# Attention stage: probability tiles turned in pairs at the end of every second slot

## The chip, the cores and the metric

One Trainium2 chip, of which the kernel uses one core. The metric is the device time of one launch in microseconds; lower is better. Three runs of the kernel before gave 4405.1, 4406.39 and 4410.22 us; the median is 4406.39 us.

## What is computed

The reference normalises `x` (4 sequences of 1024 tokens, 512 features), runs causal attention on it and a mixture of experts on it, and returns `x + attention * silu(experts)`. The part that matters here is the attention, cut to its core:

```python
q = (x @ Wq).reshape(B, S, 16, 128)      # 16 heads, rotary tables and a scale applied after
k = (x @ Wk).reshape(B, S, 4, 128)       # 4 heads of keys and values, each serves 4 query heads
v = (x @ Wv).reshape(B, S, 4, 128)
...
scores = jnp.where(causal, einsum('bhqd,bhkd->bhqk', q, k) / scale, -inf)
attn = softmax(scores, axis=-1)
out = einsum('bhqk,bhkd->bhqd', attn, v)
return out.reshape(B, S, 2048) @ Wo
```

All of it is float32. The kernel makes each float32 product from three matmuls on a high and a low part (`fp32r`): high by high, high by low, low by high.

## The kernel before

The kernel has three stages: routing, experts (to about 2130 us of the profiled span) and attention (the rest). The change is in `stage_attention` alone.

**Tiling.** There are 16 rounds, one for each pair of sequence and key/value head, and 8 steps in a round, one for each tile of 128 query tokens. Step `(it, i)` has in hand three query tiles at once: the probabilities of the tile before it, `(pit, pi)`, are turned and multiplied with the values; its own scores are finished; the next tile's q, k, v are projected; and the output projection `wo_part` of the tile two before runs. A tile `i` sees `i + 1` tiles of keys, so the step after it has `i + 1` probability tiles to treat: `tiles` is 1 to 7 in steps 1 to 7, and 8 in step 0.

**Turn, keep and use.** A probability tile (128 queries by 128 keys, for four heads) goes through four groups of instructions. `turn` (L1298) is four transposes on TensorE into one of two PSUM buffers, `a_ppt`. ScalarE's `keep_p` (L1417) copies the buffer to `a_pth`, rounded; VectorE's `keep_p` (L1525) subtracts to get the low part `a_ptl`. `use` (L1310) is three matmuls of 512 columns with the value tiles into `a_po`. `a_pth` and `a_ptl` have two places each, and so has `a_ppt`. Hence three waits: a turn of tile `k` waits for the subtraction of tile `k - 2` (`p_lo`); ScalarE's copy of tile `k` waits for the use of tile `k - 2` (`p_used`) and for its turn; the use of tile `k` waits for the subtraction of tile `k`.

**Slots.** The order on TensorE is written out by `slot_plan`. It shares the other work of a step over `tiles - 1` slots by cost: `q0` to `q3` (`q_part`, L1234, three matmuls of 512 columns each), `kv` (L1249, twelve of 256), `s2` and `s3` (`scores`, L1284 and its mask matmul L1287), `w0` and `w1` (`wo_part`, L1327). Turns 0 and 1 come ahead of slot 0. Then each slot `k` runs its pieces, then use `k`, then turn `k + 2`. After the slots come `turn_qk` (L1260, L1265: q and k turned, through the same two PSUM buffers), `w2`, `w3`, the last use, and scores 0 and 1 of the next tile.

With all pieces present the plan is:

```
step 0 (8 tiles): q0 q1 q2 | q3 | - | kv | s2 s3 | w0 | w1
step 4 (4 tiles): q0 q1 q2 q3 | s2 kv | s3 w0 w1
step 5 (5 tiles): q0 q1 q2 | q3 s2 | kv s3 | w0 w1
step 6 (6 tiles): q0 q1 q2 | q3 s2 | kv | s3 | w0 w1
step 7 (7 tiles): q0 q1 q2 | q3 | s2 | kv | s3 | w0 w1
```

ScalarE and VectorE walk the same slots in their own order. In a slot, ScalarE does the copy of v (`keep_v`), the copy of probability tile `k + 2`, then the exponentials of `s2`, `s3`; VectorE does `rope_q` (L1489, L1493) where `q3` is, `rope_k`, the maxima (L1513), then the subtraction of tile `k + 2`. In step 2 both also split the output weights and in step 6 the weights of the next round (L1430, L1549). `kv` of tiles 4 to 7 and 0 waits for `rope_q`, as both use one PSUM bank, and `wo_part` 0 waits for the rotations in that bank too. After the last slot VectorE finishes q and k (`a_qtl`, `a_ktl`, L1535), for which the next scores wait. GpSimd scales the probabilities (L1162), for which turn 0 of the next step waits, and adds the rotated halves of q and k (L1169, L1172).

Of the kernel before, what the change touches and what calls it, by code (L numbers as in the profile page):

```python
# [902 lines left out]
def slot_plan(i, val, cur, nx, wo):  # L903

    tiles = 0 if not val else (SEQ_TILES if i == 0 else i)
    slots = max(1, tiles - 1)
    pieces = []
    if nx:
        pieces += [(f"q{d}", 0.68) for d in range(DC)]
    wide = 0.17 * (i + 1) + 0.12  # L910
    early = KV_ASIDE[(i + 1) % SEQ_TILES]
    if nx and early:
        pieces.append(("kv", 1.4))
    if cur:
        pieces.append(("s2", wide))
    if nx and not early:
        pieces.append(("kv", 1.4))
    if cur:
        pieces.append(("s3", wide))
    if wo:  # L920
        pieces += [(f"w{h}", 0.68) for h in range(2)]
    whole = sum(c for _, c in pieces)
    head = min(whole, max(2.0, whole / slots))
    rest = (whole - head) / max(1, slots - 1)
    plan = [[] for _ in range(slots)]
    spent = 0.0
    for name, cost in pieces:
        middle = spent + cost / 2
        k = 0 if middle <= head or slots == 1 else 1 + int((middle - head) / max(rest, 1e-9))
        plan[min(k, slots - 1)].append(name)  # L930
        spent += cost
    return tiles, plan
# [6 lines left out]
def stage_attention(nc, x, wq, wk, wv, wo, tables, out, sc, early):  # L939
# [15 lines left out]
    with ExitStack() as ctx:  # L955
# [75 lines left out]
        def count(it, i):  # L1031

            return STEPS * it + i

        def after(it, i):
            return (it, i + 1) if i + 1 < STEPS else (it + 1, 0)

        def before(it, i):
            return (it, i - 1) if i else (it - 1, STEPS - 1)

        def begun(it, i, n=1):

            return not isinstance(it, int) or count(it, i) >= n
# [180 lines left out]
        def _(pe):  # L1224
            def q_part(it, i, d, m_free):
                if i == 0:
                    pe.wait_ge(qkv_lo, DC * it + d + 1)
                if d == 0:
                    pe.wait_ge(x_loaded[i], (it // KV_HEADS) * 32 + 32)
                    if m_free is not None:  # L1230
                        pe.wait_ge(acc_added, m_free)
                t = slice(i * P, (i + 1) * P)
                for n, (a, w) in enumerate(((xth, wh), (xth, wl), (xtl, wh))):
                    last = nc.tensor.matmul(p_m[:, :], a[:, d, t], w[:, d, 0:GROUP * HD],  # L1234
                                            start=(d == 0 and n == 0), stop=(d == DC - 1 and n == 2))
                if d == DC - 1:
                    last.then_inc(q_projected, 1)

            def kv(it, i):
                if KV_ASIDE[i]:  # L1240
                    if i == 1 and begun(it, 0):
                        pe.wait_ge(exped, 4 * count(it, 0))
                else:
                    pe.wait_ge(q_roped, count(it, i) + 1)
                dst = kv_bank(i)
                t = slice(i * P, (i + 1) * P)
                for d in range(DC):
                    for n, (a, w) in enumerate(((xth, wh), (xth, wl), (xtl, wh))):
                        last = nc.tensor.matmul(dst, a[:, d, t], w[:, d, GROUP * HD:QKV],  # L1249
                                                start=(d == 0 and n == 0), stop=(d == DC - 1 and n == 2))  # L1250
                last.then_inc(kv_projected, 1)
# [15 lines left out]
            def scores(it, i, h):  # L1267

                t4 = 4 * count(it, i)
                if h == 0:  # L1270
                    pe.wait_ge(qk_lo, 2 * count(it, i) + 2)
                if i == STEPS // 2 and h == 1:
                    pe.wait_ge(v_kept, count(it, i))
                    pe.wait_ge(k_roped, count(it, i))
                dst = p_s[h % 2]
                if h >= 2 or begun(it, i):
                    pe.wait_ge(exped, t4 + h - 1)
                width = (i + 1) * P
                for a in range(0, width, 512):
                    b = min(a + 512, width)  # L1280
                    diagonal = b == width
                    parts = ((qth, kth), (qth, ktl), (qtl, kth))
                    for n, (q, k) in enumerate(parts):
                        last = nc.tensor.matmul(dst[:, a:b], q[:, h, :], k[:, a:b],  # L1284
                                                start=(n == 0), stop=(n == 2 and not diagonal))
                    if diagonal:
                        last = nc.tensor.matmul(dst[:, b - P:b], ident_r[:, :], mask_r[:, :], start=False, stop=True)  # L1287
                last.then_inc(scored, 1)

            def turn(it, i, k):  # L1290

                r = turns[(i + 1) % STEPS] + k
                if k == 0:
                    pe.wait_ge(normed, 4 * count(it, i) + 4)
                if k >= 2:
                    pe.wait_ge(p_lo, KT * it + tri[i] + k - 1)
                for h in range(GROUP):
                    last = nc.tensor.transpose(p_pt[r % 2][:, h * P:(h + 1) * P], prob[i % 2][:, h, k * P:(k + 1) * P],  # L1298
                                               ident[:, :])
                last.then_inc(p_turned, 1)  # L1300

            def use(it, i, k):
                n = tri[i] + k
                if k == 0:
                    pe.wait_ge(v_split, count(it, i) + 1)
                    if begun(it, i):
                        pe.wait_ge(o_lo, count(it, i))
                pe.wait_ge(p_lo, KT * it + n + 1)
                for m, (v, p) in enumerate(((vh, pth), (vh, ptl), (vl, pth))):
                    last = nc.tensor.matmul(p_o[:, :], v[:, k, :], p[n % 2][:, :],  # L1310
                                            start=(k == 0 and m == 0), stop=(k == i and m == 2))
                last.then_inc(p_used, 1)
# [19 lines left out]
            def step(it, i, val=True, cur=True, nx=True, wo=True, c=None):  # L1332
                tiles, plan = slot_plan(i, val, cur, nx, wo)
                pit, pi = before(it, i)
                wit, wi = before(pit, pi)
                nit, ni = after(it, i)
                m_free = count(it, i) - 2 if wo and begun(it, i, 3) else None
                if val:
                    for k in range(min(2, tiles)):
                        turn(pit, pi, k)  # L1340
                for k, names in enumerate(plan):
                    for d in range(DC):
                        if f"q{d}" in names:
                            q_part(nit, ni, d, m_free)
                    if "kv" in names and KV_ASIDE[ni]:
                        kv(nit, ni)
                    if "s2" in names:
                        scores(it, i, 2)
                    if "kv" in names and not KV_ASIDE[ni]:
                        kv(nit, ni)  # L1350
                    if "s3" in names:
                        scores(it, i, 3)
                    for h in range(2):
                        if f"w{h}" in names:
                            wo_part(wit, wi, h, nx, ni)
                    if k < tiles - 1:
                        use(pit, pi, k)
                    if k + 2 < tiles:
                        turn(pit, pi, k + 2)
                if nx:  # L1360
                    done = KT * pit + tri[pi] if val else None
                    turn_qk(nit, ni, done + tiles - 1 if tiles >= 2 else None, done + tiles if val else None)
                if wo:
                    wo_part(wit, wi, 2, nx, ni)
                    wo_part(wit, wi, 3, nx, ni)
                if val:
                    use(pit, pi, tiles - 1)
                if nx:
                    scores(nit, ni, 0)
                    scores(nit, ni, 1)  # L1370
# [8 lines left out]
            scores(0, 0, 0)  # L1379
            scores(0, 0, 1)  # L1380
            rounds(pe, step)

        @block.scalar
# [283 lines left out]
```

## Time and profile before

| | |
|---|---|
| median of 3 runs | 4406.39 us |
| profiled execution | 4415.04 us, span from first to last instruction 4412.8 us |
| TensorE matmul busy | 4178.2 us (95%) |
| VectorE busy | 2436.8 us (55%) |
| ScalarE busy | 1885.0 us (43%) |
| GpSimd busy | 938.5 us (21%) |
| mean granted TensorE clock | 0.982 |
| turns, L1298 | 2304 transposes, 331.1 us busy |
| uses, L1310 | 1728 matmuls of 512 columns |

In a row of the timeline the first number is the start in us from the span's start and the second the duration. A matmul's duration is modelled and reaches beyond the start of the next one, so what a matmul takes of the queue is read from start to start. A row with x4 or x8 holds that many instructions, and its duration goes from the start of the first to the end of the last. Square brackets give idle time of the engine ahead of the row and what ended it.

### The profile page before, as it was taken

What the parts mean: (1) busy time and instruction counts of PE and PEld (TensorE: products, weight loads), DVE (VectorE), ACT (ScalarE), POOL (GpSimd) and SP (SyncE); (2) the same over time, 40 slices, a digit from 0 to 9 for tenths busy, and PEclk for the clock granted to TensorE, in tenths of its full rate; (3) what the DMA queues carried; (4) which work ended last, traced back from release to release, by engine and by line L of the source; (5) the groups of instructions that cost most, each with busy time, mean ns of one, the idle gap of its engine ahead of it and who ended that gap; (6) DMA issues with size and microseconds to landing.
All of it is one profiled execution on the core that took longest, in us unless ns stands there. A gap on an engine that the chain in (4) does not pass through costs nothing.

```text
span 4412.8 us, 65129 instructions
## 1 busy us (share of the span) xinstructions
PE 4178.2 (95%) x21938; PEld 3599.2 (82%) x21938; DVE 2436.8 (55%) x4352; ACT 1885.0 (43%) x3872; POOL 938.5 (21%) x1315
## 2 busy tenths in 40 slices
PE   5699999999999999999899998999989999899997
PEld 4588888888889999999788887888878888787885
DVE  6544444434344444444566666666666666666566
ACT  2333333333334444434344455444554444544444
POOL 5200000000000000000232343333433333323333
PEclk8799999999999999999999999999999999999999
DMA  7653333333334444444300022000130002200002
GB/s 255 203 172 117 116 110 115 116 112 114 109 105 155 137 144 140 152 145 140 89 25 10 24 67 87 11 24 24 55 99 11 24 14 65 82 27 25 16 21 66
DMA packets 302638, 388.31 MB, mean 88 GB/s; under 512 B 14096, under 2 KB 205584, under 8 KB 302480
## 3 DMA queue, kind: packets, MB, share of 16 engines
q1 hardware_dynamic: 282080, 331.02, 23.5%
q0 software_dynamic: 11520, 37.76, 3.0%
q10 hardware_dynamic: 8880, 17.56, 1.0%
q8 instruction: 82, 1.34, 0.1%
q14 instruction: 76, 0.62, 0.0%
HBM read 327.76 MB, written 58.53 MB: 88 GB/s over the span
## 4 chain that ended last, share of the span: by engine, by line
PE 41%; issue 4%; DVE 3%; ACT 2%; DMA 1%; POOL 0%; DVEq 0%; ACTq 0%; POOLq 0%; SPq 0%
PE a_ps L1284 9%; PE a_po L1310 8%; PE a_pm L1234 7%; PE a_pm L1327 6%; PE a_ppt L1298 5%; PE a_pm L1249 3%; PE a_ps L1249 1%; PE a_ppt L1260 1%; PE a_ps L1287 1%; ACT a_wh L1430 1%; DVE a_nmax L1513 1%; DMA a_yg<-expert_out,a_idx 1%; DVE a_wl L1549 0%; ACT a_prob L1407 0%; DVE a_ptl L1525 0%
## 5 line engine op out<-in xcount | busy, mean ns | idle before, releaser
L767 PE MATMUL e_up<-e_xth,e_up_hi 128*128 128x512 f32 (+1 forms) x2128 | 775.1, 364 | 4.6 <-DVE e_xtl L856 4.6
L767 PE MATMUL e_up<-e_xtl,e_up_hi 128*128 128x512 f32 (+1 forms) x2128 | 775.0, 364 | 0.0
L767 PE MATMUL e_up<-e_xth,e_up_lo 128*128 128x512 f32 (+1 forms) x2128 | 774.3, 364 | 0.0
L863 DVE TENSOR_TENSOR e_h<-e_up,e_gate 128x512 f32<-128x512 f32 (+1 forms) x266 | 167.1, 628 | 1085.3 <-ACT e_gate L815 1085.3
L815 ACT ACTIVATE e_gate<-e_up 128x512 f32<-128x512 f32 (+1 forms) x266 | 145.7, 548 | 1150.3 <-PE e_up L767 1150.3
L1162 POOL TENSOR_SCALAR a_prob<-a_prob,a_recip 128x896 f32<-128x896 f32 (+7 forms) x512 | 395.7, 785 | 972.9 <-DVE a_recip L1518 972.0
L1525 DVE TENSOR_TENSOR a_ptl<-a_ppt,a_pth 128x512 fp32r<-128x512 f32 x576 | 386.2, 686 | 330.2 <-ACT a_pth L1417 330.2
L1417 ACT ACTIVATE a_pth<-a_ppt 128x512 fp32r<-128x512 f32 x576 | 331.1, 596 | 530.8 <-PE a_ppt L1298 530.8
L1407 ACT ACTIVATE a_prob<-a_ps,a_nmax 128x896 f32<-128x896 f32 (+7 forms) x512 | 379.2, 742 | 294.6 <-DVE a_nmax L1513 294.5
L767 PEld LDWEIGHTS e_up<-e_xth,e_up_hi 128*128 128x128 f32 x2128 | 400.1, 188 | 54.0 <-issue 5.0
L767 PEld LDWEIGHTS e_up<-e_xth,e_up_lo 128*128 128x128 f32 x2128 | 400.0, 188 | 48.4
L767 PEld LDWEIGHTS e_up<-e_xtl,e_up_hi 128*128 128x128 f32 x2128 | 399.8, 188 | 43.8
L1513 DVE TENSOR_REDUCE a_nmax<-a_ps 128x1 f32<-128x896 f32 (+7 forms) x512 | 375.5, 751 | 43.2 <-PE a_ps L1287 37.0
L730 POOL COPY e_idx<-slots 128x4 int32 x20 | 4.0, 201 | 1786.0 <-PE e_up L754 1785.2
L779 PE MATMUL e_py<-e_down_hi,e_hth 128*128 128x512 f32 x938 | 367.9, 392 | 1.1
L779 PE MATMUL e_py<-e_down_hi,e_htl 128*128 128x512 f32 x938 | 367.7, 392 | 0.0
L779 PE MATMUL e_py<-e_down_lo,e_hth 128*128 128x512 f32 x938 | 367.1, 391 | 0.0
L1298 PE MATMUL a_ppt<-a_ident,a_prob 128*128 128x128 f32 x2304 | 331.1, 275 | 16.8 <-issue 15.1
L849 DVE TENSOR_TENSOR e_up_lo<-e_raw,e_up_hi 128x512 fp32r<-128x512 f32 x540 | 336.7, 685 | 11.6 <-ACT e_up_hi L801 11.4
L1284 PE MATMUL a_ps<-a_kth,a_qth 128*128 128x512 f32 (+3 forms) x768 | 282.8, 368 | 47.1 <-DVE a_ktl L1535 46.9
L1298 PEld LDWEIGHTS a_ppt<-a_ident,a_prob 128*128 128x128 f32 x2304 | 272.0, 141 | 65.2 <-issue 16.2
L801 ACT ACTIVATE e_up_hi<-e_raw 128x512 fp32r<-128x512 f32 x540 | 295.0, 622 | 17.4 <-DMA e_raw<-in_L_ffn_w 17.4
(245 smaller groups left out, 8520.7 us busy)
## 6 DMA issues: line engine op xcount, KB each, us to landing
e_raw<-in_L_ffn_w SPq DMA_DIRECT2D x405, 512.0 KB, 3.8
a_raw<-in_L_attn_Wq SPq DMA_DIRECT2D x16, 1024.0 KB, 5.2
a_raw<-in_L_attn_Wo SPq DMA_DIRECT2D x16, 1024.0 KB, 5.4
expert_out<-e_yo ACTq DMA_DIRECT2D x10, 1024.0 KB, 6.1
r_xin<-in_L_attn_x SPq DMA_DIRECT2D x8, 1024.0 KB, 7.6
xn_rows<-r_xn SPq DMA_DIRECT2D x8, 1024.0 KB, 5.1
xt_hi<-r_xth SPq DMA_DIRECT2D x8, 1024.0 KB, 12.8
xt_lo<-r_xtl SPq DMA_DIRECT2D x8, 1024.0 KB, 13.2
```

Source lines behind the costliest of these rows:

```text
L767: last = nc.tensor.matmul(p_up[m % 2][k][:, 0:n], ws[:, m % ROOM, k, d, :], xs[:, d, 0:n], start=(i == 0), stop=(i == 3 * DC - 1))
L779: last = nc.tensor.matmul(p_y[b][:, :], hs[m % 2][:, b * P:(b + 1) * P], ws[:, m % ROOM, :], start=(m == 0 and i == 0), stop=(m == MT - 1 ...
L849: nc.vector.tensor_tensor(place(up_lo, down_lo, k, m), halves(k, n), place(up_hi, down_hi, k, m).bitcast(F32), ALU.subtract).then_inc(lo_d ...
L1162: nc.gpsimd.tensor_scalar(a, a, recip[i % 2][:, h:h + 1], 1.0, ALU.mult, ALU.mult).then_inc(normed, 1)
L1234: last = nc.tensor.matmul(p_m[:, :], a[:, d, t], w[:, d, 0:GROUP * HD], start=(d == 0 and n == 0), stop=(d == DC - 1 and n == 2))
L1284: last = nc.tensor.matmul(dst[:, a:b], q[:, h, :], k[:, a:b], start=(n == 0), stop=(n == 2 and not diagonal))
L1298: last = nc.tensor.transpose(p_pt[r % 2][:, h * P:(h + 1) * P], prob[i % 2][:, h, k * P:(k + 1) * P], ident[:, :])
L1310: last = nc.tensor.matmul(p_o[:, :], v[:, k, :], p[n % 2][:, :], start=(k == 0 and m == 0), stop=(k == i and m == 2))
L1407: nc.scalar.activation(prob[i % 2][:, h, 0:n], p_s[h % 2][:, 0:n], ACT.Exp, bias=nmax[i % 2][:, h:h + 1], accum_out=total[i % 2][:, h:h + ...
L1417: nc.scalar.activation(pth[n % 2][:, :], p_pt[r % 2][:, :], ACT.Copy).then_inc(p_hi, 1)
L1513: nc.vector.tensor_reduce(nmax[i % 2][:, h:h + 1], p_s[h % 2][:, 0:(i + 1) * P], AX_X, ALU.max, negate=True).then_inc(maxed, 1)
L1525: nc.vector.tensor_tensor(ptl[n % 2][:, :], p_pt[r % 2][:, :], pth[n % 2][:, :].bitcast(F32), ALU.subtract).then_inc(p_lo, 1)
```

## The change

In TensorE's slot loop, the turn that stood at the end of each slot is now done for two tiles at the end of each even slot, and not at all in odd ones. Slot 0 ends with turns 2 and 3, slot 2 with turns 4 and 5, slot 4 with turns 6 and 7, as far as there are tiles. The uses, the other pieces, every wait, and the order of all other engines are unchanged.

```diff
                     if k < tiles - 1:
                         use(pit, pi, k)
-                    if k + 2 < tiles:
-                        turn(pit, pi, k + 2)
+                    if k % 2 == 0:
+                        for later in range(k + 2, min(k + 4, tiles)):
+                            turn(pit, pi, later)
                 if nx:
```

## Rows read from the trace of the kernel before

**Rows 1.** Busy time by window: us, PE, PEld, DVE, ACT, POOL, PEclk, DMA share, GB/s.
```profile
2500.00:3000.00 500.00, 474.94 (x2690) 404.73 (x2689) 327.44 (x593) 245.32 (x520) 171.56 (x256) 0.99 0.14 44
```

**Rows 2.** Waits of TensorE over the span: us in total, times, longest us.
```profile
PE a_ps L1284 <- DVE a_ktl L1535: 46.9, 36, 4.1
PE a_pm L1327 <- DVE a_rs L1493: 28.3, 31, 1.6
...
PE a_po L1310 <- DVE a_ptl L1525: 9.9, 15, 1.1
```

**Rows 3.** Timeline of TensorE, step 0 of round 5: start us, us, instruction.
```profile
2834.49 1.06 PE L1298 MATMUL a_ppt<-a_ident,a_prob 128*128 128x128 f32 x8
...
2838.16 0.60 PE L1298 MATMUL a_ppt<-a_ident,a_prob 128*128 128x128 f32 x4
2838.51 0.48 PE L1234 MATMUL a_pm<-a_wh,a_xth 128*128 128x512 f32 x1
2838.82 0.40 PE L1234 MATMUL a_pm<-a_wl,a_xth 128*128 128x512 f32 x1
...
2839.76 0.40 PE L1310 MATMUL a_po<-a_pth,a_vl 128*128 128x512 f32 x1
2839.99 0.60 PE L1298 MATMUL a_ppt<-a_ident,a_prob 128*128 128x128 f32 x4
...
2841.13 0.60 PE L1298 MATMUL a_ppt<-a_ident,a_prob 128*128 128x128 f32 x4
...
2843.48 0.40 PE L1310 MATMUL a_po<-a_pth,a_vl 128*128 128x512 f32 x1
...
2845.00 0.45 PE L1310 MATMUL a_po<-a_pth,a_vh 128*128 128x512 f32 x1
...
2851.82 0.39 PE L1310 MATMUL a_po<-a_pth,a_vl 128*128 128x512 f32 x1
```

**Rows 4.** Timeline of ScalarE in the same step.
```profile
2840.63 0.60 ACT L1417 ACTIVATE a_pth<-a_ppt 128x512 fp32r<-128x512 f32 x1 [1.24 <-PE a_ppt L1298]
...
2852.31 0.60 ACT L1423 ACTIVATE a_oth<-a_po 128x512 fp32r<-128x512 f32 x1 [1.49 <-PE a_po L1310]
```

**Rows 5.** Timeline of VectorE in the same step.
```profile
2840.63 0.68 DVE L1493 TENSOR_TENSOR a_rs<-a_pm,a_rot 128x512 f32<-128x512 f32 x1
```

**Rows 6.** Timeline of the last step 0, ScalarE, VectorE and TensorE.
```profile
4376.53 0.60 ACT L1417 ACTIVATE a_pth<-a_ppt 128x512 fp32r<-128x512 f32 x1 [2.14 <-PE a_ppt L1298]
...
4377.16 0.69 DVE L1525 TENSOR_TENSOR a_ptl<-a_ppt,a_pth 128x512 fp32r<-128x512 f32 x1 [1.65 <-ACT a_pth L1417]
...
4377.91 0.50 PE L1310 MATMUL a_po<-a_pth,a_vh 128*128 128x512 f32 x1 [0.34 <-DVE a_ptl L1525]
...
4378.24 0.39 PE L1310 MATMUL a_po<-a_ptl,a_vh 128*128 128x512 f32 x1
```

**Rows 7.** Timeline of TensorE: four transposes of q behind a wait.
```profile
2717.67 0.66 PE L1260 MATMUL a_ppt<-a_ident,a_qk 128*128 128x128 f32 x4 [2.46 <-POOL a_qk L1169]
```

**Rows 8.** Timeline of step 6, round 5: TensorE, VectorE, TensorE.
```profile
2939.28 0.22 PE L1287 MATMUL a_ps<-a_mask_r,a_ident_r 128*128 128x128 f32 x1
...
2940.48 1.08 DVE L1513 TENSOR_REDUCE a_nmax<-a_ps 128x1 f32<-128x896 f32 x1
...
2947.16 0.49 PE L1284 MATMUL a_ps<-a_kth,a_qth 128*128 128x512 f32 x1 [1.75 <-DVE a_ktl L1535]
```

**Rows 9.** Timeline of step 5, round 5: VectorE, TensorE.
```profile
2916.20 0.68 DVE L1493 TENSOR_TENSOR a_rs<-a_pm,a_rot 128x512 f32<-128x512 f32 x1
...
2917.06 0.36 PE L1249 MATMUL a_pm<-a_wh,a_xth 128*128 128x256 f32 x1
```

**Rows 10.** Timeline of TensorE, step 3 of a later round: `wo_part` 0.
```profile
3021.44 0.47 PE L1327 MATMUL a_pm<-a_woh,a_oth 128*128 128x512 f32 x1 [0.30 <-DVE a_rs L1493]
```

**Rows 11.** Timeline of TensorE after the longest kind of wait for issue.
```profile
2741.51 1.09 PE L1298 MATMUL a_ppt<-a_ident,a_prob 128*128 128x128 f32 x8 [2.69 <-issue]
...
2742.74 0.63 PE L1234 MATMUL a_pm<-a_wl,a_xth 128*128 128x512 f32 x1
```

## The prediction

> **What bounds the kernel now.** I read the windows first: in a 500 us stretch of the attention stage TensorE is busy 475 us at a granted clock of 0.99, VectorE 327 us, ScalarE 245 us and GpSimd 172 us [rows 1]. So TensorE's queue sets the end, and what an edit is worth is what it adds to or takes from the starts in that queue. Next the table of waits of TensorE [rows 2]: its two largest entries are 46.9 us for `scores` behind `a_ktl` and 28.3 us for `wo_part` behind `a_rs`; waits of `use` for VectorE's `a_ptl` are 9.9 us in 15 places, and no wait of `turn` for `a_ptl` stands there at all. Whether the change makes one is the question. For that I laid the instructions in time against the order that the code gives, step by step (the code's `step(it, i)`; I write T2 for the turn of probability tile 2, U1 for the use of tile 1). The fences show step i = 0 of round 5, with eight tiles [rows 3 to 5]; the other rounds (counted from 0) have the same spacings to about 0.02 us.
>
> **What moves.** By `slot_plan` and the new loop, the turns that move are T3, T5, T7 in step 0, T3 in steps 4 and 5, T3 and T5 in steps 6 and 7: nine in a round, 144 in the kernel's 16 rounds. Each goes up past the pieces of one odd slot and past one use. The order on ScalarE, VectorE, GpSimd and SP does not move, nor does any DMA. Steps 1 to 3 are untouched.
>
> **TensorE's own time.** A turn is four transposes. Row 2838.16 lasts 0.60 us for four, each some 0.27 long, so they start 0.11 apart; the next matmul starts 0.35 after the turn began, and it holds the queue 0.31 (2838.51 to 2838.82) where one after another matmul takes 0.23 [rows 3]. A turn between matmuls is therefore 0.35 + 0.08 = 0.44 us. Two in a row: the x8 row has 7 spacings in 1.06 - 0.27 = 0.79 us, 0.11 each, and the following matmul pays the 0.08 once [rows 3]. Eight spacings, 0.87 us, against twice 0.44: the join drops one slow start (0.08) but turns one 0.03 spacing into a full 0.11. The saving rounds to nothing, and a moved turn is worth 0.44 us of shift and no more. In an odd slot every piece starts 0.44 us later than before; from the end of its use on, everything is where it was.
>
> **The wait that appears.** T(k+3) overwrites the PSUM buffer of tile k+1, so it waits for `p_lo` of tile k+1. That tile's copy by ScalarE waits for U(k-1), since the SBUF pair `pth`, `ptl` has two places. Before, a whole odd slot and U(k+1) lay in between; now only what stands in slot k, then U(k) and T(k+2).
> From the last matmul of U(k-1) the chain is: to the copy's start 0.49 (matmul 2851.82, ScalarE's `a_oth` 2852.31, the same kind of release) [rows 3, 4]; copy to subtraction 0.63 (4376.53 to 4377.16); subtraction to the released instruction on TensorE 0.75 (4377.16 to 4377.91) [rows 6]. Sum 1.87 us.
> The cover is 0.23 (rest of U(k-1)) + pieces of slot k + 0.70 (U(k), three times 0.23) + 0.44 (T(k+2)) = 1.37 us + pieces.
> - Step 0, slot 2, has no piece at all: from T3 (2839.99) to T4 (2841.13) are 1.14 us, a turn and a use [rows 3]. T5 would be ready 1.37 us after U1's last matmul and is released after 1.87: **0.50 us idle**. In clock time: U1's last matmul moves from 2839.76 to 2840.20, the copy starts at 2840.69 (it started at 2840.63 [rows 4]), the subtraction at 2841.32, T5 at 2842.07, where the queue reaches it at 2841.57. VectorE is free then: the second product of `rope_q`, the last thing ahead of that subtraction, starts at 2840.63 and lasts 0.68 [rows 5], and it hangs on the subtraction of tile 2 and on q3, neither of which is later by more than some 0.03.
> - A first transpose after an idle wait also starts its successor late: four take 0.66 us in place of 0.60 [rows 3, 7]. That is **0.05 us** more.
> - Behind T5 in TensorE's queue stand kv, U3, the scores and all the rest, so the 0.55 us is paid in full. The next late partners are `wo_part` in step 2 and `scores` of step 6; both are released by VectorE chains that themselves start from TensorE's turns of the same step, so they move along and absorb nothing.
> - Step 0, slot 4, holds both scores. From U3's last matmul (2843.48) to U4 (2845.00) are 1.52 us, 1.08 without T5 [rows 3]; with U4 (0.75) and T6 (0.44) T7 comes after 2.27 us against 1.87: 0.40 to spare. Every other T5 has kv or a scores of eight tiles in slot k. Kv takes 1.4 us (T4 at 2841.13 to U3's last matmul at 2843.48, less 0.44 and 0.47), those scores six matmuls of 0.23 and one short one: 0.9 us to spare. Every T3 waits for tile 1, turned at the step's start, with at least three q_parts (nine times 0.23) ahead.
> Tiles of a step 0 with all its pieces occur in rounds 1 to 15: 15 times. 15 x 0.55 = **8.3 us**. The last step 0, behind the last round, has only uses and turns behind its two wo_parts; there the old order already idles before U2, U4 and U6, and the waits for T5, T7 take the place of those: -0.3 to 0 us, taken as 0.
>
> **Shifts of 0.44 us in the odd slots.** They cost nothing where the consumer has time or is late for another reason:
> - Step 6, slot 3: the mask matmul of the third scores moves from 2939.28 to 2939.72, but VectorE starts its maximum only at 2940.48, after a weight split; so the wait at 2947.16 (1.75 us, some 2 us with the spacing), which makes up most of the 46.9 us, stays as long [rows 2, 8].
> - Step 5, and 6 alike: kv waits for `rope_q`. Its second product starts at 2916.20 and releases after about 0.75, at 2916.95; kv starts at 2917.06 [rows 9]. Kv itself does not move (T3 is ahead of it either way), and `rope_q` is held by the subtraction of tile 2, which doesn't move either. Margin 0.1 us.
> - Step 4: wo_part 0 waits for `rope_k` behind kv. With T3 gone its cover is U1 (0.70) and the scores of five tiles (three matmuls of 0.23, three and a mask of about 0.11), 1.8 us. In step 3 scores of four tiles alone (0.75) stand there, and the wait is 0.30 [rows 10]: the chain takes 1.1 us or so, and 0.7 is left.
>
> **Bounds of the unknown wait.** No row shows a turn that waits for `a_ptl`. If the copy followed the last use as soon as it follows a last transpose (T3's last starts at 2839.99 + 0.33, the copy at 2840.63: 0.31 [rows 3, 4]), the idle time would be 0.32 and the sum, with no slow restart, 4.8 us. If the restart costs what it does for a 512-column matmul (4377.91 to 4378.24, 0.33 for 0.23 [rows 6]), it is 0.60 a time, 9.0 us. Nothing below zero: TensorE has the same instructions. I take 0.55, as `keep_o` is the row with the same producer, a use's last matmul.
>
> **Forecast.** The profiled execution took 4415.0 us (span 4412.8), 8.6 above the median of 4406.4; the sum is a difference and is laid on the median: 4406.4 + 8.3 = 4414.7 us, 0.19% more. A difference under 0.2% (8.8 us) is about what a measurement of this kernel can't tell from no change, so this forecast lies just inside it.
>
> **Rivals.**
> 1. The shifts reach a chain (ends on the slow side). Place: `scores` at the end of step 6 or kv in step 5. It decides if VectorE's maximum of slot 3 is pushed by the late mask matmul, that is if VectorE comes free before 2939.98, or if `rope_q` comes over 0.1 us later. Price up to 0.44 us in 15 rounds, 6.6 us: 4421 us. Against it: VectorE is 0.5 us behind there [rows 8]. Chance 0.14.
> 2. The joins pay. If a transpose after a transpose kept the 0.03 spacing, each of 144 joins would save 0.08 us, 11.7 us: 4403 with the new wait, 4394.7 without. The x8 row speaks against it. Chance 0.06, a third of it the faster value.
> 3. The new wait isn't felt: an edge in the reading of `p_lo`, or a later wait takes it up. 4406.4 us. For it speaks only that TensorE idles some 30 us in step 6 that a shift could eat; the chain there starts from the step's own turns. Chance 0.12.
> 4. The clock falls in or after the doubled turns. After one 2.69 us wait eight transposes were followed by nine matmuls or so of 0.63 us where 0.40 is usual, about 2 us lost [rows 11]: the clock is at the lower of its levels there, 1.2 GHz for 2.4. Were that so at each new wait, 15 x 2 = 30 us on top: 4445 us. The matmuls after the pair at 2834.49 run without it, and the matmul after 1.75 us of idleness lasts 0.49, as others behind a wait do [rows 3, 6, 8]. Chance 0.02. The Trainium skill, page "TensorE: Matmul & The Clock Gate", Part 4, says that a transpose doesn't hold the clock up as a matmul does, which speaks against putting eight in a row; by it each of the 144 joins could cost those 2 us, an estimated 290 us. The trace has seven such pairs in every round, at the head of the steps, with no fall after them.
>
> **Numbers.** Forecast 0.66; with its own bounds it spans 4411.5 to 4416.5, and about two fifths of it lie above 4415.2. The 80% range goes down to the unfelt wait and up to the first rival: 4404.5 to 4421. Slower by over 0.2%: 0.26 + 0.13 + 0.02 = 0.41; faster: 0.03; within: 0.56.
>
> **What the profile would show.** Right: a new entry in TensorE's waits, a turn for `a_ptl`, 15 or so times at 0.3 to 0.5 us, all in step 0 ahead of T5; x8 rows of transposes inside the steps with 0.11 spacings; the a_ktl and a_rs entries as large as before. Wrong: turns that wait in other steps, an a_ktl entry some 6 us larger, or no new entry with a time near 4406.

## The result and the profile after

The changed kernel takes 4423.4 us (median of 9; 4417.1 to 4426.1) against 4408.4 us (median of 9; 4405.1 to 4410.2): a ratio of 1.0033, 95% interval 1.0025 to 1.0042, so 15 us slower. The forecast had +8.3 us and a range up to 4421.

TensorE's waits in the changed kernel, attention stage (us in total, times, longest us); they answer to [rows 2]:

```profile
PE a_ps L1284 <- DVE a_ktl L1536: 47.5, 36, 4.2
PE a_pm L1327 <- DVE a_rs L1494: 28.4, 31, 1.6
PE a_ppt L1298 <- issue: 14.1, 4, 4.8
PE a_po L1310 <- DVE a_ptl L1526: 10.0, 15, 1.1
...
PE a_ppt L1298 <- DVE a_ptl L1526: 5.7, 16, 0.4
```

The last row is new, a turn that waits for `a_ptl`. The waits for `a_ktl` and `a_rs` and the wait of `use` for `a_ptl` differ from before by 0.1 to 0.6 us; those for issue were 15.1 us and are 1.0 us less. Fifteen of the 16 new waits are T5 of step 0, where the forecast put them, at 0.35 to 0.36 us; the sixteenth, 0.28 us, is T5 in step 7 of the last round. TensorE's timeline in step 0 of round 5, to set beside [rows 3]:

```profile
2841.81 0.39 PE L1310 MATMUL a_po<-a_pth,a_vl 128*128 128x512 f32 x1
2842.05 0.39 PE L1310 MATMUL a_po<-a_pth,a_vh 128*128 128x512 f32 x1
...
2842.74 0.60 PE L1298 MATMUL a_ppt<-a_ident,a_prob 128*128 128x128 f32 x4
2843.70 0.66 PE L1298 MATMUL a_ppt<-a_ident,a_prob 128*128 128x128 f32 x4 [0.36 <-DVE a_ptl L1526]
2844.12 0.36 PE L1249 MATMUL a_ps<-a_wh,a_xth 128*128 128x256 f32 x1
```

T4 starts at 2842.74 and T5 0.96 us later, where a turn takes 0.44 of the queue: 0.52 idle, and 0.66 for 0.60 behind it. ScalarE and VectorE of the same stretch give the chain:

```profile
2842.32 0.60 ACT L1418 ACTIVATE a_pth<-a_ppt 128x512 fp32r<-128x512 f32 x1 [1.31 <-PE a_po L1310]
```
```profile
2842.96 0.69 DVE L1526 TENSOR_TENSOR a_ptl<-a_ppt,a_pth 128x512 fp32r<-128x512 f32 x1
```

From U1's last matmul (2841.81) the copy starts after 0.51, the subtraction after 0.64 more, T5 0.74 later: 1.89 us.

To see where the rest went I laid both traces' TensorE instructions side by side, step by step, and took the length of every step (first start to first start of the next). I count rounds from 0; 3, 7, 11 and 15 are the last of their sequences, and the other twelve I call ordinary:

```
step           0      1      2      3      4      5      6      7    sum
after-before  +8.5   +0.2   -1.0   -0.1   -0.0   +0.2   +7.0   +0.0  +14.8 us over all rounds
```

Step 0 is 0.53 us longer in twelve rounds and 0.61 to 0.64 in rounds 4, 8 and 12, 8.2 us in all, as forecast (15 times 0.55); the rest of the 8.5 stands mostly in the opening step 0, which has no turn. Step 6 is not as forecast. It is 1.3 to 1.6 us longer in rounds 1, 2, 8 and 9, 5.7 us in all, and unchanged in the other ordinary ones. In rounds 3, 7 and 11, where the idle time ahead of its last scores is 4.3 us long in either kernel, it is 0.4 us shorter once and about 1 us longer twice, 1.6 us in all.

The two profiled executions differ by 11.6 us and not by 14.8, since the stages ahead of attention, which have no edit, took 2.9 us less in the changed one. Against their medians the profiled executions are 6.6 us (before) and 2.7 us (changed) long. So the parts of the profile and the 15.0 us of the medians agree only roughly.

Now step 6 itself. TensorE at the end of step 6 of round 2 of the changed kernel, and then round 5:

```profile
2518.61 0.39 PE L1310 MATMUL a_po<-a_pth,a_vl 128*128 128x512 f32 x1
2520.77 0.49 PE L1284 MATMUL a_ps<-a_kth,a_qth 128*128 128x512 f32 x1 [1.77 <-DVE a_ktl L1536]
2521.10 0.39 PE L1284 MATMUL a_ps<-a_ktl,a_qth 128*128 128x512 f32 x1
...
2521.87 0.63 PE L1284 MATMUL a_ps<-a_ktl,a_qth 128*128 128x512 f32 x1
2522.30 0.63 PE L1284 MATMUL a_ps<-a_kth,a_qtl 128*128 128x512 f32 x1
```
```profile
2949.31 0.49 PE L1284 MATMUL a_ps<-a_kth,a_qth 128*128 128x512 f32 x1 [1.77 <-DVE a_ktl L1536]
...
2950.57 0.40 PE L1284 MATMUL a_ps<-a_kth,a_qtl 128*128 128x512 f32 x1
```

In round 2 six matmuls of 512 columns start 0.43 apart where 0.23 is usual, and one 0.53. Windows of 3 us (busy by engine, then PEclk, DMA share, GB/s) show why: clock 0.60 there, 1.00 in round 5.

```profile
2521.10:2524.10 3.00, 3.00 (x10) 2.42 (x9) 1.76 (x3) 0.00 (x0) 0.97 (x1) 0.60 0.92 317
...
2949.60:2952.60 3.00, 3.00 (x17) 2.49 (x17) 2.06 (x4) 0.28 (x1) 1.01 (x2) 1.00 0.84 311
```

The granted clock fell from its upper level (2.4 GHz) to the lower (1.2 GHz) behind an idle stretch of 1.77 us that the kernel before has too, at 1.75 us [rows 8]. In the profile before it fell there in none of the 12 ordinary rounds (all but 3, 7, 11 and the last).

### The profile page after: what moved, and what is told of

It is laid out like the page before. It is cut to its first block, busy times and chain, and to the rows that moved or that the text cites. A ratio compares the mean times of both kernels' runs of the same rounds, so it can differ in the third digit from the quotient of the medians.

```text
span 4424.4 us, 65129 instructions
## 1 busy us (share of the span) xinstructions
PE 4186.1 (95%) x21938; PEld 3607.9 (82%) x21938; DVE 2437.9 (55%) x4352; ACT 1887.6 (43%) x3872; POOL 940.2 (21%) x1315
## 4 chain that ended last, share of the span: by engine, by line
PE 40%; DVE 4%; issue 4%; ACT 2%; DMA 1%; POOL 0%; DVEq 0%; ACTq 0%; POOLq 0%; SPq 0%
PE a_ps L1284 9%; PE a_po L1310 7%; PE a_pm L1234 7%; PE a_pm L1327 6%; PE a_ppt L1298 5%; PE a_pm L1249 3%; PE a_ps L1249 1%; PE a_ppt L1260 1%; PE a_ps L1287 1%; DVE a_ptl L1526 1%; ACT a_wh L1431 1%; DVE a_nmax L1514 1%; DMA a_yg<-expert_out,a_idx 1%; DVE a_rs L1494 0%; DVE a_rc L1490 0%
## 5 line engine op out<-in xcount | busy, mean ns | idle before, releaser
L1298 PE MATMUL a_ppt<-a_ident,a_prob 128*128 128x128 f32 x2304 | 312.8, 276 | 21.4 <-issue 14.1
L1298 PEld LDWEIGHTS a_ppt<-a_ident,a_prob 128*128 128x128 f32 x2304 | 264.3, 142 | 53.8 <-issue 15.1
```

## The experiments

Twelve kernels ran. The difference is taken to the runs of the kernel before on the same chip, whose median was 4407.9 to 4408.7 us. "Stretch" is the idle time ahead of the scores that end step 6, from start to start less 0.233 for the last use's last matmul; "falls" counts the ordinary rounds, of 12, in whose step 6 slow matmuls follow it. Both come from the one profiled execution of each kernel.

```
kernel         median us  - before  stretch us    falls  turns moved
before           4408.4       -     1.91 - 1.92     0    none
changed          4423.4     +15.0   1.92 - 1.93     4    9 a round
t5_alone         4419.2     +11.0   1.91            0    T5 of step 0
t5_back          4414.6      +6.4   1.92 - 1.93     5    all but T5 of step 0
work_055         4410.8      +2.5   1.90 - 1.91     0    none
idle_long        4423.6     +15.7   1.97            11   none
s6_only          4414.6      +6.7   1.92 - 1.93     4    T3, T5 of step 6
after_short      4409.1      +1.2   1.82            0    9 a round
after_not6       4420.2     +11.5   1.91 - 1.92     0    all but step 6
before_short     4402.7      -6.0   1.81            0    none
base_ls          4395.5     -12.7   0.17 - 0.18     0    none
base_s3n         4397.7     -10.2   1.04            0    none
after_s3n        4401.9      -6.7   1.05 - 1.06     0    9 a round
s3n_short        4390.5     -18.2   0.94            0    none
```

### Which moved turn costs what

My theory A was that T5's wait is the whole cause. The rival B was that the joined turns bring the slow ends. `t5_back` puts one turn back, `t5_alone` moves only that one.

```diff
-                            turn(pit, pi, later)
+                            if not (i == 0 and later == 5):
+                                turn(pit, pi, later)
+                    elif i == 0 and k == 3:
+                        turn(pit, pi, 5)
```

> The changed kernel with one of its moved turns put back: T5 of step 0 again stands at the end of slot 3. The other eight moved turns of a round stay moved, seven joins among them. Theory A (the wait of T5 is the whole cause, and the six slow step-6 ends, +7.0 us in the profile, follow from the 0.53 us that it adds to each round): the time is that of before, 4408 us, within 4 us; step 0 is back at 18.44 us, and step 6 has no more matmuls 0.43 us apart than before. Theory B (the slow step-6 ends come from the joined turns themselves): 4415 us, with them still in rounds 1, 2, 8, 9.

4414.6 us, ratio 1.0015 (1.0006 to 1.0024). In its profile step 0 is back (-0.05 us a round), yet step 6 is 7.9 us longer in all, with falls in rounds 0, 1, 2, 5 and 6. Theory A is refuted: the slow ends need no T5 wait. They are not in B's four rounds either, so which rounds are hit changes with the kernel.

```diff
-                    if k + 2 < tiles:
+                    if k + 2 < tiles and not (i == 0 and k == 3):
                         turn(pit, pi, k + 2)
+                    if i == 0 and k == 2 and tiles > 5:
+                        turn(pit, pi, 5)
```

> The kernel before with one turn moved: T5 of step 0 from the end of slot 3 to the end of slot 2. Theory A: the same loss as the full change, 4423 us (4419 to 4426), of which 8 us is idle time ahead of T5 and the rest slow matmuls at the end of step 6. Theory B (joins bring the slow ends): 4416.5 us, 8.0 above before, with step 6 as before.

4419.2 us, ratio 1.0024 (1.0015 to 1.0033), inside A's range (4419 to 4426) and 2.7 above B's number. The profile speaks for B's half: 0.47 us in step 0 of every round (7.1 in all) and no fall in ordinary rounds. In the profiles the wait and the slow ends are two effects, each from other moved turns. But this median is some 4 us more than the wait accounts for; this is taken up behind `after_not6`.

```diff
-                for h in range(GROUP):
+                for h in [n % GROUP for n in range(extra)] + list(range(GROUP)):
```

`extra` is 5 for T4 of step 0 and 0 for every other turn.

> The kernel before with five more transposes (the first of the turn done over, same values) in T4's turn of step 0, slot 2: 0.55 us of TensorE work in each round in the place of the idle time, no new wait, no turn moved. Theory A1 (slow step-6 ends depend on when in time the 1.75 us idle stretch of step 6 comes, so on the length of a round, however it is filled): 8.2 us of work plus slow ends as in the changed kernel, 4421 to 4425 us. Theory A2 (they come from the added idle time, which lowers TensorE's activity): 4416.5 us and step 6 as before.

4410.8 us, ratio 1.0004 (0.9995 to 1.0013). The length of a round alone isn't it (A1 refuted): in the profile step 0 is longer by 0.54 us as in the changed kernel, and no ordinary step 6 is slow. But A2's 4416.5 is missed as well, by 6 us on the fast side. In the profile two waits for issue of some 5 us are gone, ahead of step 3 of rounds 13 and 14: a third effect, taken up below.

### Why step 6 is slow

In step 6 of round 5, counted from the step's first transpose, TensorE reaches the last use at 16.33 us before and at 16.30 in `t5_back` and the changed kernel; the scores are released at 18.94 and at 18.92 to 18.93. The two joins of that step save TensorE about 15 ns each, and its queue is idle 15 to 20 ns longer. That became theory I. Four kernels test it from four sides.

```diff
+                if i == STEPS - 2 and cur and nx:
...
+                    nc.vector.reciprocal(spare[:, :], total[i % 2][:, 2:4]).then_inc(spared, 1)
                 if cur:
                     invert(it, i, 1)
```

> The kernel before, every turn in its old place, with one small reciprocal more on VectorE in step 6, ahead of keep_qk (its result is used by nothing): the idle stretch ahead of the scores that end step 6 grows from 1.91 us (start to start, less the 0.23 of the last use) to some 1.98. Theory I (the slow matmuls at the end of step 6 come where that stretch is a little longer than it was, and the joined turns only did that, by 0.02 us): slow matmuls in about 4 to 8 of the 12 ordinary rounds, 1.2 to 1.6 us each, and 4408 + 1 + 6 to 11 = 4415 to 4420 us. Theory J (the joined turns themselves bring them): none, and 4409.5 us.

4423.6 us, ratio 1.0038 (1.0024 to 1.0052), more than I forecast: the stretch is 1.97 us, and the clock falls in 11 of 12 ordinary rounds. So one reciprocal on VectorE, with no turn moved, makes the stretch 0.06 us longer and costs 15.7 us; in the profile step 6 is 1.5 to 1.7 us longer in nearly every ordinary round. Its row of round 5 and the window behind it:

```profile
2952.67 0.49 PE L1286 MATMUL a_ps<-a_kth,a_qth 128*128 128x512 f32 x1 [1.81 <-DVE a_ktl L1537]
...
2954.01 0.63 PE L1286 MATMUL a_ps<-a_kth,a_qtl 128*128 128x512 f32 x1
```
```profile
2953.00:2956.00 3.00, 3.00 (x11) 2.37 (x10) 1.95 (x3) 0.00 (x0) 0.97 (x1) 0.64 0.89 311
```

`after_short` goes the other way, with one transpose done twice in T5's turn of step 6:

```diff
-                for h in range(GROUP):
+                for h in ([0] if i == 5 and k == 5 else []) + list(range(GROUP)):
```

> The changed kernel with one transpose more (its first done twice, same values) in T5's turn of step 6. TensorE has 0.11 us more work there, all of it inside the idle stretch that follows, which shrinks from 1.93 to 1.82 us. Theory I: the slow matmuls at the end of step 6 go in the ordinary rounds, 7 us are saved by adding work, and what stays is T5's wait of step 0: 4417 us. Theory J: as the changed kernel, 4423 us.

4409.1 us, ratio 1.0005 (0.9995 to 1.0014): 14 us faster than the changed kernel by added work. The falls are gone, as theory I says; step 0 keeps its +8.4. That the sum isn't 4417 is again the two waits for issue, gone here too. A row of round 1 and its window:

```profile
2385.89 0.49 PE L1284 MATMUL a_ps<-a_kth,a_qth 128*128 128x512 f32 x1 [1.66 <-DVE a_ktl L1536]
```
```profile
2386.20:2389.20 3.00, 3.00 (x17) 2.49 (x16) 2.03 (x4) 0.31 (x1) 0.99 (x1) 1.00 0.97 287
```

`s6_only` joins the turns of step 6 alone, and `after_not6` joins all but those. The edit of `after_not6`, against the changed kernel (`s6_only` has the two cases the other way round):

```diff
-                    if k % 2 == 0:
+                    if i == STEPS - 2:
+                        if k + 2 < tiles:
+                            turn(pit, pi, k + 2)
+                    elif k % 2 == 0:
```

> The kernel before with the turns of step 6 alone joined (T3 beside T2, T5 beside T4). Theory I: both joins lie in this step, so TensorE reaches the idle stretch 0.02 to 0.03 us sooner, the stretch is 1.93 us, and slow matmuls come as in the changed kernel: 4408 + 6 = 4414 us, step 0 as before. If the joins of other steps did it: 4408 us.

4414.6 us, ratio 1.0015 (1.0006 to 1.0024), the forecast number, with falls in rounds 0, 1, 6, 13.

> The changed kernel with step 6 in its old order (joins stay in steps 0, 4, 5 and 7), same number of instructions. Theory I (slow matmuls at the end of step 6 come from an idle stretch that the joins of that step lengthened from 1.91 to 1.93 us): stretch back at 1.91 us, no slow matmuls in the ordinary rounds, T5's wait of step 0 stays: 4408 + 8 = 4416 us. Theory J (any joins): 4423 us.

4420.2 us, ratio 1.0025 (1.0016 to 1.0034). No falls in the profile, and its attention stage is 8.3 us longer than before's, all of it step 0. The median lies 4 us above what theory I gave and 3 below the changed kernel. Its stretch is 1.913 to 1.918 us.

Whether clocks fell in the runs without a profile can be read in part, as the mean granted clock of each run is on record. Averaged over a kernel's runs it is 0.9837 to 0.9839 in the kernel before, 0.9816 in the changed kernel, 0.9819 and 0.9820 in `t5_back` and `s6_only`, and 0.9796 in `idle_long`: the falls are not a matter of one profiled execution. `after_not6` is at 0.9823 and `t5_alone` at 0.9821, nearly as low, while `after_short` and `after_s3n` (below), which keep T5's wait but have a shorter stretch, are at 0.9842. So the two kernels with T5's wait and the old stretch ran longer at the lower clock than the kernel before. This would fit falls in some of their runs, which their profiles don't have, and the 3 to 4 us by which both medians are too high; where the clock fell in those runs is not on record, and the profiled run of the kernel before is itself at 0.982 without such a fall, so it isn't shown. The length alone doesn't pick the round either: in `t5_back` stretches of 1.93 us are followed by a fall in rounds 5 and 6 and by none in rounds 4 and 9. What does is open.

### The waits for issue

`before_short` is the kernel before with the edit of `after_short`.

> The kernel before with the one transpose more that after_short has, in T5's turn of step 6. In the profile of after_short two waits for issue, 5.3 and 5.5 us ahead of step 3 of rounds 13 and 14, which are in the profiles of the kernels before and after, are gone, as in work_055; both have more TensorE instructions. Theory K (the place of TensorE's instructions decides on those two waits, nothing else): they go here too, and the time is 4408 - 11 = 4397 us. Theory L (they went for another reason, the timing of the changed order or of the added 0.55 us): 4408 us.

4402.7 us, ratio 0.9982 (0.9973 to 0.9991), halfway between K's 4397 and L's 4408: the kernel before is faster with one transpose of work more. TensorE around the start of step 3 of round 13, first before, then here:

```profile
3994.16 0.22 PE L1287 MATMUL a_ps<-a_mask_r,a_ident_r 128*128 128x128 f32 x1
3999.67 1.97 PE L1298 MATMUL a_ppt<-a_ident,a_prob 128*128 128x128 f32 x8 [5.29 <-issue]
```
```profile
3991.09 0.22 PE L1287 MATMUL a_ps<-a_mask_r,a_ident_r 128*128 128x128 f32 x1
3991.15 1.04 PE L1298 MATMUL a_ppt<-a_ident,a_prob 128*128 128x128 f32 x8
```

And the rows of the two waits tables (total, times, longest), before and here:

```profile
PE a_ppt L1298 <- issue: 15.1, 4, 5.3
...
PE a_pm L1249 <- DVE a_rs L1493: 1.5, 1, 1.5
```
```profile
PE a_ppt L1298 <- issue: 5.1, 2, 2.7
PE a_pm L1249 <- DVE a_rs L1493: 5.0, 3, 1.8
```

The place is the back edge of the last written loop over rounds, the jump from its end to its start. Theory K holds for the two waits, and the transposes behind them ran at the slow clock too (1.97 us for eight, 1.04 usual). Part of it comes back: in step 3 of both rounds kv, which did not wait before, now waits 1.8 us for `a_rs` (second row). Steps 2 and 3 together are 6.2 and 6.1 us shorter in the two rounds. The median moved by 6.0 and not by 12. The other kernels without these waits show about the same, each against its own runs of the kernel before: `work_055` is 5.6 us below before plus its 8.1 us of longer step 0, `after_short` 7 us below before plus its 8.4, `s3n_short` (below) 8 us under the kernel without the added transpose. The profiled run of the kernel before is 6.6 us above its median, so its waits for issue may be longer than in an ordinary run. That is open. The Trainium skill, page "Runtime: NRT & Kernel Launch", section "Instruction fetch mechanics", says that a taken branch whose target is outside the window of instructions held makes the engine stop for a fetch. That fits: an instruction or five more of TensorE shift the loop. None of the runs shows a fetch itself.

### Taking the idle stretch away

`base_ls` does the last two weight splits of step 6 behind `keep_qk`:

```diff
-                        if split[d] == k and nx_round(it):
+                        if split[d] == k and nx_round(it) and d < 2:
...
                     keep_qk(nit, ni)
+                for d in range(2, DC):
+                    if split[d] is not None and nx_round(it):
+                        split_qkv(it + 1, d)
```

`base_s3n` moves only the last split, on VectorE into step 7 and on ScalarE to the end of step 6:

```diff
+                if i == STEPS - 1 and nx and nx_round(it):
+                    split_qkv(it + 1, 3)
                 if cur:
                     invert(it, i, 0)
...
-                        if split[d] == k and nx_round(it):
+                        if split[d] == k and nx_round(it) and d < 3:
```

> The kernel before with the last two of four weight splits of step 6 done after q and k are kept, on ScalarE and VectorE, so that the scores behind them need not wait. All theories: the a_ktl wait of step 6 (1.75 us, some 1.9 with the slow restart) goes in 15 rounds, 28 us: 4380 us, if the late splits don't hold q_part 2 of step 7. If slow ends need that idle stretch, none is left in step 6.

4395.5 us, ratio 0.9971 (0.9959 to 0.9984): half of what I expected. Step 6 gets 1.73 us shorter, but use 0 of step 7 waits 1.3 us for the subtraction that the late splits now hold up.

> The kernel before with the last of four weight splits of step 6 moved: on ScalarE behind keep_o of step 6, on VectorE behind the two subtractions that open step 7. The idle stretch of step 6 shrinks from 1.91 to about 1.0 us in 15 rounds (14 us), use 0 of step 7 shouldn't wait, and q_part 3 of step 7 has its weights in time: 4394 us, no slow matmuls at the end of step 6 in ordinary rounds.

4397.7 us, ratio 0.9976 (0.9966 to 0.9986), 4 us above the forecast: 0.87 us less in every step 6, and step 7 as before in ordinary rounds. `after_s3n` puts the change on top, `s3n_short` the edit of `after_short` instead:

> The changed kernel with the weight split of base_s3n. With the stretch of step 6 at about 1.05 us no slow matmuls can follow it, so the change costs the wait of T5 alone: base_s3n (4397.7 in the last call) plus 8 us, 4406 us. If the 7 us of slow matmuls come with the joins whatever the stretch: 4413 us.

4401.9 us, ratio 0.9985 (0.9976 to 0.9994). Each against its own runs of the kernel before, it is 3.5 us above `base_s3n`, where I had 8; in the profiles step 0 costs the same 8.4 us and no fall follows in ordinary rounds. With room in the stretch the joined turns bring no slow ends. The profile has the missing part in other places: step 6 of rounds 3, 7 and 11 is 1.0, 1.5 and 1.5 us shorter than in `base_s3n`, step 7 of the same rounds about 0.4.

> base_s3n with the one transpose more of before_short. Theory K: the two waits for issue of rounds 13 and 14 go: 4397.7 - 11 = 4387 us, faster than both kernels. Theory L: 4398 us.

4390.5 us, ratio 0.9957 (0.9943 to 0.9970), 3 us above the forecast. It beats both kernels, by 18 and 33 us, with every turn in its old place.

## Why the prediction was wrong

- **TensorE sets the end, and a moved turn is neutral in itself:** right as far as the sum goes. The join's saving, which "rounds to nothing", is about 15 ns; its own figures (0.87 against twice 0.44) gave 10. Taken as nothing, it hid that in step 6 two of them come just ahead of an idle stretch and lengthen it by 0.015 to 0.02 us.
- **The new wait:** right in step 0, in count and size. The chain from U1 took 1.89 us for 1.87, the slow restart is 0.66 for 0.60, and the fifteen step 0s grew by 8.2 us for 8.3. "Every other T5 has kv or a scores of eight tiles" misses step 7 of the last round, which has no next tile and so no kv: T5 waits 0.28 us there. All other moved turns run without a wait; in step 0 T7 follows T6 by 0.44.
- **The shifts of 0.44 us:** right. kv, `wo_part` and the maximum of step 6 found their inputs; the a_ktl entry grew by 0.6 us, not by the 6.6 of rival 1.
- **Step 6 "stays as long", and the clock holds behind it:** the step that failed. The wait stayed, within 0.02 us; what follows it did not. I took "the matmul after 1.75 us of idleness lasts 0.49, as others behind a wait do" for evidence that the clock is safe there. It showed that it had not fallen, not how near it was. Rival 4 had the mechanism, a fall of some 2 us a time, tied to the wrong places (T5's wait and the joins), and had a chance of 0.02. A fall costs 1.3 to 1.6 us a time here, and step 6 is 7.0 us longer in the profile, 5.7 of it in the four ordinary rounds with falls. The forecast had nothing for it.
- **Eight transposes in a row:** from the Trainium skill, page "TensorE: Matmul & The Clock Gate", Part 4, by which a transpose doesn't count as work for the clock as a matmul does, the prediction took them as a danger. The traces don't bear that out: the profile of `after_not6` has seven joins a round and no fall in an ordinary round, and `idle_long` has no joined turn and falls in 11 of 12.

In the profile the 14.8 us of the attention stage are then 8.2 of wait and 7.0 in step 6, less some 0.4 elsewhere. In the medians, whose difference is 15.0, the parts are less sharp: `after_not6` keeps 11.5 and `s6_only` 6.7, together 18, and `t5_alone` with `t5_back` 17. How the 2 to 3 us too much arise is open. A small part of the miss is the base: the forecast was laid on 4406.4 us, the median of three runs, and nine gave 4408.4.

## What to carry to other kernels

Ask of every idle stretch of TensorE of a microsecond or two whether the clock holds behind it, and whether the edit makes it longer, even by 0.02 us; that a matmul behind it is fast in one profile is no proof of room. Shorten the wait that ends such a stretch rather than the work in front of it. And before a few microseconds are put down to an edit, look at the waits for issue at loop starts: they come and go with the number of instructions.

## What the runs showed of the hardware

- In these profiles a stretch of 1.90 to 1.918 us was followed by no fall of the clock in any ordinary round of four kernels, one of 1.92 to 1.93 by falls in 4 or 5 of 12 in three kernels, one of 1.97 in 11 of 12. Behind a fall five or six matmuls of 512 columns start 0.43 us apart for 0.23. The mean granted clock over all runs goes the same way, but is also low in two kernels whose profiles have no such fall.
- One transpose more of 0.11 us in each round took 14 us off the changed kernel and 6 us off the kernel before.
- Two waits for issue of 4.3 to 5.3 us at a loop's back edge are in the profiles of all ten kernels (before and changed among them) whose TensorE instructions are as many as before, and in none of the four that have more.
